# Square and Gaussian over two pairs of tiles between exp and ln, and the second filter in two 64-row halves

**Trace summary.** The page is one execution under the profiler, slowest core; times in us unless marked ns, Lnnn a source line. Parts: engine busy times, 40 slices in busy tenths (PEclk is TensorE's granted clock), DMA queues, the critical chain, the costliest instruction groups (busy, mean ns, idle before and its releaser), DMA issues.

```text
span 2961.8 us, 47381 instructions
## 1 busy us (share of the span) xinstructions
PE 2922.9 (99%) x8777; PEld 1186.1 (40%) x8777; DVE 2705.4 (91%) x4624; ACT 2916.7 (98%) x2179; POOL 2533.4 (86%) x1348
## 2 busy tenths in 40 slices
PE   6999999999999999999999999999999999999998
PEld 2444444444444444444444444444444444444443
DVE  4999999999999999999999999999999999999998
ACT  6999999999999999999999999999999999999997
POOL 4888888888888888888898888888888888888886
PEclk8999999999999999999999999999999999999999
DMA  8999999999999999999999999999999999999995
GB/s 233 274 276 277 290 294 293 281 281 269 292 272 288 281 277 298 281 268 285 284 292 283 282 283 285 282 278 285 280 281 282 284 289 281 277 287 278 283 279 153
DMA packets 192676, 822.95 MB, mean 278 GB/s; under 512 B 28689, under 2 KB 61457, under 8 KB 127121
## 3 DMA queue, kind: packets, MB, share of 16 engines
q1 hardware_dynamic: 111376, 556.35, 61.6%
q10 hardware_dynamic: 81280, 266.40, 35.7%
HBM read 814.25 MB, written 8.39 MB: 278 GB/s over the span
## 4 chain that ended last, share of the span: by engine, by line
PE 98%; DMA 1%; DVE 0%; SPq 0%; issue 0%; DVEq 0%; ACT 0%; POOL 0%
PE filt_ps L587 62%; PE z_ps L583 33%; DMA adj_sb<-distances 1%; PE z_ps L602 1%; PE z_ps L594 1%; PE z_ps L598 1%; PE z_ps L603 0%; PE z_ps L591 0%; DVE product L380 0%; SPq L200 0%; DMA squares<-adj_sq 0%; DVE yt L388 0%; SPq L203 0%; SPq L190 0%; SPq L182 0%
## 5 line engine op out<-in xcount | busy, mean ns | idle before, releaser
L285 POOL TENSOR_TENSOR factor<-sq_wide,rft 128x1024 f32<-128x1024 f32 x1024 | 2414.2, 2362 | 393.1 <-DVE product L380 269.3
L587 PE MATMUL filt_ps<-h,weights_sb 128*128 128x512 f32 x4096 | 1898.4, 606 | 16.9 <-DVE product L380 16.2
L380 DVE SCALAR_TENSOR_TENSOR product<-filt_ps,b_col,factor 128x512 f32<-128x512 f32 x2048 | 1518.9, 744 | 141.1 <-PE filt_ps L587 135.1
L388 DVE TENSOR_REDUCE yt<-product 128x4 f32<-128x512 f32 x2048 | 1386.3, 680 | 0.5 <-DVE product L380 0.5
L587 PEld LDWEIGHTS filt_ps<-h,weights_sb 128*128 128x128 f32 x4096 | 736.9, 190 | 1143.4 <-issue 971.0
L511 ACT ACTIVATE soft<-z_ps,weights_sb 128x2048 f32<-128x2048 f32 x512 | 1044.3, 2040 | 20.4 <-PE z_ps L583 20.2
L583 PE MATMUL z_ps<-gauss,weights_sb 64*128 64x512 f32 x4096 | 1026.9, 618 | 1.9 <-ACT soft L511 1.9
L519 ACT ACTIVATE h<-soft 128x2048 f32<-128x2048 f32 x512 | 1019.0, 1990 | 0.2
L500 ACT ACTIVATE sq<-dist_wide,weights_sb 128x1024 f32<-128x1024 f32 x512 | 629.3, 1229 | 8.7 <-DMA weights_sb<-weights 7.5
L583 PEld LDWEIGHTS z_ps<-gauss,weights_sb 64*128 64x128 f32 x4096 | 369.2, 186 | 540.1 <-issue 511.5
L505 ACT ACTIVATE gauss<-sq 128x1024 f32<-128x1024 f32 x512 | 580.4, 1134 | 0.1
(11 more groups left out here) (42 smaller groups left out, 279.0 us busy)
## 6 DMA issues: line engine op xcount, KB each, us to landing
sq_wide<-squares SPq DMA_DIRECT2D x512, 1024.0 KB, 13.2
dist_wide<-distances ACTq DMA_DIRECT2D x1016, 256.0 KB, 8.5
squares<-adj_sq SPq DMA_DIRECT2D x512, 8.0 KB
x_sb<-x_t SPq DMA_DIRECT2D x64, 64.0 KB, 7.8
adj_sb<-distances SPq DMA_DIRECT2D x64, 64.0 KB, 13.9
out_t<-out_sb SPq DMA_DIRECT2D x64, 64.0 KB, 13.5
dist_wide<-distances SPq DMA_DIRECT2D x8, 256.0 KB, 5.7
weights_sb<-weights SPq DMA_DIRECT2D x1, 545.5 KB, 6.2
```

Of the source, the lines that this page charges most:

```text
L285: nc.gpsimd.tensor_tensor(factor[:, n % R_RING, :, :].rearrange("p u (c j) -> p u c j", c=GROUPS), sq_wide[:, p % RING, :, n % 2, :].rearr ...
L380: nc.vector.scalar_tensor_tensor(out=product[:, c, :], in0=filt_ps[:, c, :], scalar=b2_col[:, 0:1], in1=factor[:, n % R_RING, c % 2, :], o ...
L388: nc.vector.tensor_reduce(yt[:, odd, first:first + (GROUPS - 1) * ROWS + 1:ROWS], product[:, c, :].rearrange("p (r j) -> p r j", r=GROUPS) ...
L587: return nc.tensor.matmul(filt_ps[:, c, :], w2_sb[:, :], h[:, buf, c, :], start=True, stop=True)
```

**Timings so far.**

| what | value |
|---|---|
| median of three runs | 2968.03 us |
| the profiled execution, its span | 2963.63 us, 2961.8 us |
| TensorE busy | 2922.9 us (99%) |
| ScalarE busy | 2916.7 us (98%) |
| VectorE busy | 2705.4 us (91%) |
| GpSimd busy | 2533.4 us (86%) |
| DMA | 822.95 MB, 278 GB/s; queues 61.6% and 35.7% of 16 engines |
| granted clock of TensorE | 0.995 |

**Task.**

```python
def ssp(v): return jax.nn.softplus(v) - LN2

def gnn(r, e, A, W1, b1, W2, b2, Wa, Wd1, bd1, Wd2, bd2):   # B 64, N 128, NF 128, NG 64
    offsets = jnp.linspace(0.0, 5.0, 64)
    width = offsets[1] - offsets[0]
    coeff = -0.5 / (width * width)
    g = jnp.exp(coeff * (e[:, :, :, None] - offsets) ** 2)
    h = ssp(jnp.einsum('bijg,fg->bijf', g, W1) + b1)        # first filter
    Wf = jnp.einsum('bijf,gf->bijg', h, W2) + b2            # second filter
    rf = jnp.einsum('bjd,fd->bjf', r, Wa)
    Wf = Wf * A[:, :, :, None]
    y = jnp.einsum('bjf,bijf->bif', rf, Wf * A[:, :, :, None])
    y = ssp(jnp.einsum('bif,df->bid', y, Wd1) + bd1)
    return jnp.einsum('bid,ed->bie', y, Wd2) + bd2

h = jnp.maximum(layernorm(x), 0.0)                          # x, adj: (64, 128, 128) fp32
out = x + gnn(h, adj, adj, ...)
```

**Change tried.** Square and Gaussian work on two pairs at a time, one of them ahead of each ln, and exp follows ln. The ring of distances grows from 4 to 8 pairs, Gaussians from 2 to 4, and soft has two buffers. The second filter of each chunk is two matmuls on rows 0 to 63 and 64 to 127, added in PSUM, each second half behind a wait for the first. The load of x of the second batch is issued earlier.

```diff
@@ -14,6 +14,7 @@
 PAIRS = TILES // 2
 CHUNKS = 4
 RING = 4
+D_RING = 8
 R_RING = 4
 CUTOFF = 5.0
 
@@ -102,11 +103,11 @@
         out_sb = sb("out_sb", [P, F])
 
 
-        dist_wide = sb("dist_wide", [P, RING, 2, HALF])
+        dist_wide = sb("dist_wide", [P, D_RING, 2, HALF])
         sq_wide = sb("sq_wide", [P, RING, 2, 2, HALF])
         sq = sb("sq", [P, 2, 2, HALF])
-        gauss = sb("gauss", [P, 2, 2, HALF])
-        soft = sb("soft", [P, CHUNKS * HALF])
+        gauss = sb("gauss", [P, 4, 2, HALF])
+        soft = sb("soft", [P, 2, CHUNKS * HALF])
         h = sb("h", [P, 2, CHUNKS, HALF])
         factor = sb("factor", [P, R_RING, 2, HALF])
         product = sb("product", [P, CHUNKS, HALF])
...
@@ -157,7 +161,7 @@
         out_written = sem("out_written")
 
 
-        FILT_CREDIT, TAKEN_CREDIT, SUM_CREDIT, X_CREDIT, OUT_CREDIT = 8, 16, 4, 1, 32
+        A_CREDIT, B_CREDIT, TAKEN_CREDIT, SUM_CREDIT, X_CREDIT, OUT_CREDIT = 2, 6, 16, 4, 1, 32
         FIRST_SLOTS = 3
         LOADS = 16 * 2
         WEIGHTS = 16
@@ -170,9 +174,13 @@
         def slots_before(b):
             return FIRST_SLOTS + SLOTS * b
 
-        def loads_of(b, p, copies):
-
-            return 16 * copies * ((PAIRS // RING) * b + p // RING + 1)
+        def loads_of(b, p, copies, ring):
+
+            return 16 * copies * ((PAIRS // ring) * b + p // ring + 1)
+
+        def by_two(b, p):
+
+            return (PAIRS // 2) * b + p // 2 + 2
 
         block = ctx.enter_context(nc.Block())
 
...
@@ -225,14 +233,13 @@
             load(0, 0)
             sp.dma_start(weights_sb[:, :], weights).then_inc(weights_in, 16)
             load_dist(0, 1)
+            load(1, 1)
             store_squares(0)
             load_dist(0, 2)
             load_dist(0, 3)
             sp.wait_ge(squares_stored, STORES)
             for p in range(RING):
                 load_squares(0, p)
-            sp.wait_ge(batch_in[0], LOADS)
-            load(1, 1)
 
             def store(b, count):
                 sp.wait_ge(slot_done, count)
...
@@ -375,7 +382,10 @@
 
                 g = b * PAIRS + p
                 n = 2 * p + c // 2
-                dve.wait_ge(filt_ready, FILT_CREDIT + CHUNKS * g + c + 1)
+                if c == 1:
+                    dve.wait_ge(filt_a, A_CREDIT + g + 1)
+                else:
+                    dve.wait_ge(filt_b, B_CREDIT + 3 * g + (c + 3) // 2)
                 dve.wait_ge(factor_done, b * TILES + n + 1)
                 nc.vector.scalar_tensor_tensor(
                     out=product[:, c, :], in0=filt_ps[:, c, :], scalar=b2_col[:, 0:1],
...
@@ -490,37 +500,50 @@
 
                 t = 2 * (p % 2)
                 for u in range(2):
-                    act.dma_start(dist_wide[u * M:(u + 1) * M, p % RING, :, :],
-                                  distances[b, p // 2, u, t:t + 2, :].partition_broadcast(M)).then_inc(dist_in[p % RING], 16)
-
-            def square(b, p, used):
-                if used is not None:
-                    act.wait_ge(gauss_done, used)
-                act.wait_ge(dist_in[p % RING], loads_of(b, p, 2))
-                nc.scalar.activation(sq[:, p % 2, :, :], dist_wide[:, p % RING, :, :], ACT.Square,
+                    act.dma_start(dist_wide[u * M:(u + 1) * M, p % D_RING, :, :],
+                                  distances[b, p // 2, u, t:t + 2, :].partition_broadcast(M)).then_inc(dist_in[p % D_RING], 16)
+
+            def first_square(p):
+                act.wait_ge(dist_in[p], loads_of(0, p, 2, D_RING))
+                nc.scalar.activation(sq[:, p, :, :], dist_wide[:, p, :, :], ACT.Square,
                                      bias=offs_col[:, 0:1]).then_inc(sq_done, 1)
 
-            def gaussians(b, p):
-                act.wait_ge(sq_done, PAIRS * b + p + 1)
-                nc.scalar.activation(gauss[:, p % 2, :, :], sq[:, p % 2, :, :], ACT.Exp, scale=COEFF).then_inc(gauss_done, 1)
-
-            def exp_z(g, safe_z, read):
+            def first_gaussians(p):
+                act.wait_ge(sq_done, p + 1)
+                nc.scalar.activation(gauss[:, p, :, :], sq[:, p, :, :], ACT.Exp, scale=COEFF).then_inc(gauss_done, 1)
+
+            def squares_of_two(b, p):
+
+                d = p % D_RING
+                act.wait_ge(gauss_done, by_two(b, p) - 1)
+                act.wait_ge(dist_in[d], loads_of(b, p, 2, D_RING))
+                act.wait_ge(dist_in[d + 1], loads_of(b, p + 1, 2, D_RING))
+                nc.scalar.activation(sq[:, :, :, :], dist_wide[:, d:d + 2, :, :], ACT.Square,
+                                     bias=offs_col[:, 0:1]).then_inc(sq_done, 1)
+
+            def gaussians_of_two(b, p):
+                act.wait_ge(sq_done, by_two(b, p))
+                nc.scalar.activation(gauss[:, p % 4:p % 4 + 2, :, :], sq[:, :, :, :], ACT.Exp,
+                                     scale=COEFF).then_inc(gauss_done, 1)
+
+            def exp_z(g, buf, safe_z):
+
                 act.wait_ge(z_ready, 2 * g + 2)
-                if read is not None:
-                    act.wait_ge(h_done, read)
-                nc.scalar.activation(soft[:, :], z_all, ACT.Exp,
+                nc.scalar.activation(soft[:, buf, :], z_all, ACT.Exp,
                                      bias=b1_col[:, 0:1]).then_inc(z_taken if safe_z else exp_done, 1)
 
             def ln_z(g, buf, safe_z):
 
-                act.wait_ge(filt_ready, FILT_CREDIT - CHUNKS + CHUNKS * g)
+                act.wait_ge(filt_a, A_CREDIT - 1 + g)
+                act.wait_ge(filt_b, B_CREDIT - 3 + 3 * g)
                 if safe_z:
                     act.wait_ge(z_taken, g + 1)
-                    nc.scalar.activation(h[:, buf, :, :].rearrange("p c e -> p (c e)"), soft[:, :], ACT.Ln, bias=0.5,
+                    nc.scalar.activation(h[:, buf, :, :].rearrange("p c e -> p (c e)"), soft[:, buf, :], ACT.Ln, bias=0.5,
                                          scale=0.5).then_inc(h_done, 1)
                 else:
                     act.wait_ge(clamp_done, g + 1)
-                    nc.scalar.activation(soft[:, :], soft[:, :], ACT.Ln, bias=0.5, scale=0.5).then_inc(ln_done, 1)
+                    nc.scalar.activation(soft[:, buf, :], soft[:, buf, :], ACT.Ln, bias=0.5,
+                                         scale=0.5).then_inc(ln_done, 1)
 
             def exp_hidden(count):
                 act.wait_ge(slot_done, count)
@@ -530,61 +553,72 @@
                 act.wait_ge(soft_d_exp, turn)
                 nc.scalar.activation(hd[:, :], soft_d[:, :], ACT.Ln, bias=0.5, scale=0.5).then_inc(hd_done, 1)
 
-            def batch(b, last, safe_z):
+            def batch(b, left, safe_z):
+
                 for p in range(PAIRS):
                     g = b * PAIRS + p
-                    more = not last or p + 2 < PAIRS
-                    over = (p + 2) // PAIRS
-                    if more:
-                        square(b + over, (p + 2) % PAIRS, g + 1)
+
+                    def follows(ahead):
+                        return left is None or ahead < PAIRS + left
+
+
+                    if p % 2 == 0 and follows(p + 2):
+                        gaussians_of_two(b + (p + 2) // PAIRS, (p + 2) % PAIRS)
+                    if p % 2 == 1 and follows(p + 3):
+                        squares_of_two(b + (p + 3) // PAIRS, (p + 3) % PAIRS)
                     ln_z(g, p % 2, safe_z)
-                    ahead = p + 6
-                    if not last or ahead < PAIRS:
-                        act.wait_ge(sq_done, g + 3)
-                        load_dist(b + ahead // PAIRS, ahead % PAIRS)
-                    if more:
-                        gaussians(b + over, (p + 2) % PAIRS)
+                    if follows(p + 10):
+
+                        act.wait_ge(sq_done, by_two(b, p + 2))
+                        load_dist(b + (p + 10) // PAIRS, (p + 10) % PAIRS)
                     if p == STEP_EXP:
                         exp_hidden(slots_before(b) + 1)
                     if p == STEP_LN:
                         ln_hidden(b + 1)
-                    if not last or p + 1 < PAIRS:
-                        exp_z(g + 1, safe_z, g + 1)
+                    if follows(p + 1):
+                        exp_z(g + 1, (p + 1) % 2, safe_z)
 
             nc.scalar.preload_act_table_set("natural_log_exp_and_others")
             act.wait_ge(cleared, 4)
             act.wait_ge(weights_in, WEIGHTS)
             for p in range(2):
-                square(0, p, None)
-                gaussians(0, p)
+                first_square(p)
+                first_gaussians(p)
                 act.wait_ge(sq_done, p + 1)
                 load_dist(0, p + RING)
+            for p in range(RING + 2, D_RING + 2):
+                load_dist(p // PAIRS, p % PAIRS)
+            squares_of_two(0, 2)
             act.wait_ge(flag_set, 1)
             safe = act.value_load(z_safe[0:1, 0:1], min_val=0, max_val=1)
             with act.If(safe > 0):
-                exp_z(0, True, None)
-                with act.Fori(0, B - 1) as b:
```

(100 more changed lines are left out.)

**After the run.** The kernel now needs 3.4% more time.

The changed kernel takes 3071.38 us (median of 4 runs, 3065.31 to 3075.27), the one before 2969.1 us beside it: a ratio of 1.0336, 95% interval 1.0307 to 1.0365. It is 102 us slower; 2925 us were forecast. TensorE's granted clock is 0.995 as before.

The account below looks back on a forecast made before the run. The prediction took ScalarE and TensorE together to bound the loop: 5.6 us per pair instead of 5.68, over 512 pairs 41 us saved, 2927 us. It predicted 2925 us, 8 times in 10 between 2885 and 2985.

Parts of the forecast that it names:

- the sum of the loop: Over two pairs: ScalarE 1.85 + 1.85 + 1.97 us, TensorE 5.2, hand-overs about 0.3; 11.2 us, taken as 5.6 per pair.
- ScalarE and TensorE both hold the loop, and only a change that relieves both shortens it: Loop over 512 tile pairs before the change: ScalarE takes 5.63 us, TensorE 5.55, so both must be relieved.
- ScalarE needs 5.50 us per pair: ScalarE's squares and Gaussians of two pairs save 0.13 us per pair: 5.50 us, or 5.55 with the hidden layer.
- TensorE's twelve halves take 5.2 us: TensorE's twelve matmul halves per pair, two passes each, two side by side at 0.43 us: 5.2 us.
- The changes between whole and half array are gone from the pairs: TensorE no longer switches between whole and half array within pairs; assumed in its 5.2 us.
- a little more: TensorE's need beyond 5.55 us in the two pairs of eight with slot work, before the change; no size given.
- From an ln's end TensorE has one period to finish the first filter; over two pairs the loop is 11.2 us: Exp directly after ln leaves TensorE one period, not one and a Gaussian, for the first filter: 5.6 us per pair.
- DMA at 287 GB/s might hold it: DMA engines, at 97% and 278 GB/s, would have to move 1.61 MB in 5.6 us, 287 GB/s.
- Slower by four waits for a first half, 3030 us: Waits idle half the array 0.13 us each; TensorE's share 5.7 us, 5.8 per pair, 3030 us; chance of slower 0.18.

**Why the prediction was wrong.**

Two names first. A plain pair is one of the six pairs of a batch without slot work; a double step is ScalarE's square or Gaussian of two pairs.

The main cause: with the second filter in halves, each slot costs TensorE about 0.56 us more over a plain pair than it did, and ScalarE's new order leaves no slack to take slot work up. From the start of the second filter's last pass to the start of the first filter's first pass a plain pair now takes 0.11 us (0.52 before), but the two pairs of a batch with slot work take 1.00 and 1.38 us (0.86 and 1.21 before). The slot work over a plain pair doubled, from 1.03 to 2.16 us per batch. It shows as waits of exp, the largest 1.50 us, and the two exps behind the slots came 6.45 and 7.06 us after the ones before, instead of 5.84 and 5.64. With the slots' matmuls put on 64 rows (half of their sums left out), so that the array is never taken whole, the time fell from 3071 to 2991 us, and the batch from 47.18 to 45.92 us, where it was 45.51 before the change. With ScalarE's order given more slack, the double step put between ln and exp, it fell to 3005 us.

**The step that failed** is the sum of the loop: it gave the slot work no term after the change and took 5.6 us for each of the eight pairs, 44.8 us per batch. The batch took 47.18 us. Slot pairs took 3.57 and 3.95 us from the second filter's first pass to the first filter's first pass, plain pairs 2.67: 2.18 us per batch that were put at nothing.

Point by point:

- *ScalarE and TensorE both hold the loop, and only a change that relieves both shortens it.* That neither alone shortens it is borne out. With ScalarE's new order and the second filter left on the whole array the kernel took 2965.0 us, ratio 1.000: TensorE's chain was as before. With the halves in the old order of ScalarE, and the slots on 64 rows, it took 2974.4 us, ratio 1.0015, paced by ScalarE's 5.64 us. That relieving both shortens it no run showed.
- *ScalarE needs 5.50 us per pair.* The steps took what was forecast: double square 1.90, double Gaussian 1.80, ln 1.80, exp 1.85 us from start to start. Away from the slots, exps with the double square between them came 5.54 to 5.56 us apart. With the double Gaussian between them they came 5.67 us apart, though that is 5.45 us of work, as the exp waits for the first filter.
- *TensorE's twelve halves take 5.2 us.* Right for a plain pair: 5.25 us from one first filter to the next where nothing held it back.
- *The changes between whole and half array are gone from the pairs.* True of six pairs in eight. The slot matmuls still use the whole array: they start 0.52 us behind the last half pass, where the next half pass would start 0.11 us behind it. The forecast named slot work only as "a little more" in the kernel before.
- *From an ln's end TensorE has one period to finish the first filter; over two pairs the loop is 11.2 us.* The mechanism and its size were right for plain pairs: two of them took 11.21 to 11.23 us. In one, the exp starts 5.58 us behind the recorded end of the ln whose h TensorE took: 0.13 to the second filter, 2.67 to the first, 2.15 to its last pass, 0.63 to the exp. ScalarE's own work there is 5.45 or 5.55 us. So nothing was left for a slot, and four times 11.2 us and 2.2 us of slot work make 47.0 us. TensorE was relieved in sum: 8 x (5.55 - 5.25) = 2.4 us per batch gained and 1.13 lost at the slots. It could not use the gain, since it cannot run ahead of ln, and could not catch up on the loss.
- *DMA at 287 GB/s might hold it.* It was not put to the test, as the kernel moved 268 GB/s. GpSimd waited for squares 8.7 us in 1000.
- *Slower by four waits for a first half, 3030 us.* The outcome came nearer to this in time, but not by that way. The starts of passes on the two halves are 0.11 to 0.32 us apart, and in plain pairs this is hidden: the 5.25 us above contain it. The four waits were not taken out in any run.

The parts do not add up: ScalarE's new order alone gave 0%, the halves alone 1.05%, both together 3.36%. With the halves alone TensorE had one exp, one ln, one square and two Gaussians from ln's end to the exp that reads its filter, 5.64 + 0.94 = 6.6 us; with both parts it had 5.5. A slot pair took 6.8 us from its first matmul at 1534.40 to the exp at 1541.22. Against 6.6 us that is a wait of some tenths (0.37 us was seen with the halves alone), against 5.5 it is 1.3 and the hand-overs.

What stays open: the changed kernel with slots on 64 rows is still 0.84% over before, with an exp that waits 0.79 us. Part of it is what the second slot still takes (0.56 us from filter to filter, 0.11 in a plain pair). Part may be the later end of the first filter: half of the fourth chunk now comes between its passes, and from its first pass to its last it takes 2.15 us, 1.40 before. The two were not tried apart. Nor was a kernel timed that has the slots on halves and keeps their whole sums, which takes twice the matmuls.

**What to carry to other kernels.**

When two engines feed each other, sum the loop for the worst stage of the round and not for the average one. Rare work in it adds in full as soon as the slack is smaller than the lump, though both engines have idle time in the mean. Before a matmul is split to spare changes between whole and half array, look for the rare whole-array matmuls in between, and put those on the halves too or expect each to pay for its own change. Two parts of a change that each trade slack for throughput have to be tested together: neither of these showed the 3.4% by itself.

**What the runs showed of the hardware.**

Two matmul streams on 64 rows each, over different banks, kept two passes of 512 columns going per 0.43 us in the changed kernel, also when a pass added to a bank that the other half had written just before: 24 passes in 5.25 us.

ScalarE's recorded length says little of its pace. Exp over 2048 columns averaged 2040 ns before and 1962 ns with ScalarE's new order alone, ln 1990 and 1900 ns, while an instruction that waited for nothing started 1.80 us behind ln and 1.85 us behind exp in both. The 98% busy of before was no sign that a ScalarE saving would show: TensorE was at 99% beside it.
